# Both gated layers open with one plain pair instead of two, the token sums are taken from float32 copies, and the last normalization takes a square root

**Profiler page.** One profiled execution on the slowest core, in us unless ns is written; L12 is line 12 of the kernel. 1 busy time (PEld: TensorE's weight loads), 2 busy tenths in 40 slices (PEclk: granted clock), 3 DMA queues, 4 the chain that ended last, 5 costly groups with the idle time before them and its releaser, 6 DMA issues.

```text
span 710.6 us, 8629 instructions
## 1 busy us (share of the span) xinstructions
PE 696.2 (98%) x3136; PEld 562.3 (79%) x3136; DVE 437.2 (62%) x796; ACT 313.8 (44%) x520; POOL 333.4 (47%) x271
## 2 busy tenths in 40 slices
PE   8999999999999999999999999999999999999993
PEld 6688877787888888888888878888888887888882
DVE  5789967995894533434465598343446765363666
ACT  4466676733333633425544243452544356532022
POOL 1110588854886574684540496567534104624000
PEclk9999999999999999999999999999999999999997
DMA  8998020000101111201200201120022101200012
GB/s 305 377 246 214 1 89 2 1 1 31 59 30 59 56 49 45 90 30 60 89 30 1 89 28 33 50 84 30 30 73 61 30 1 31 86 33 1 0 43 77
DMA packets 17177, 46.99 MB, mean 66 GB/s; under 512 B 2288, under 2 KB 2544, under 8 KB 16112
## 3 DMA queue, kind: packets, MB, share of 16 engines
q1 hardware_dynamic: 16272, 40.16, 16.8%
q0 software_dynamic: 864, 6.29, 4.3%
HBM read 44.35 MB, written 2.10 MB: 65 GB/s over the span
## 4 chain that ended last, share of the span: by engine, by line
PE 89%; DVE 7%; issue 1%; DMA 1%; ACT 0%; POOL 0%; SPq 0%; ACTq 0%; DVEq 0%
PE bank L1808 27%; PE bank L1810 27%; PE bank L1809 27%; PE bank L1830 2%; PE bank L1927 1%; DVE wd_lo L1563 1%; DVE rest L1592 1%; DMA x_f<-in_xT 1%; PE bank L1951 1%; PE bank L1959 1%; PE bank L1953 1%; DVE xs_lo L1622 1%; DVE hT L1554 1%; PE bank L1866 1%; PE bank L1859 1%
## 5 line engine op out<-in xcount | busy, mean ns | idle before, releaser
L1808 PE MATMUL bank<-xT_hi,up_hi 128*128 128x512 f32 x390 | 154.2, 395 | 1.5 <-DVE xT_lo L1303 1.3
L1810 PE MATMUL bank<-xT_hi,up_lo 128*128 128x512 f32 x390 | 152.2, 390 | 0.0
L1809 PE MATMUL bank<-xT_lo,up_hi 128*128 128x512 f32 x390 | 151.9, 390 | 0.0
L544 POOL TENSOR_TENSOR up_lo<-raw,up_hi 128x1024 fp32r<-128x1024 f32 (+1 forms) x35 | 76.4, 2188 | 134.3 <-ACT up_hi L743 129.8
L1808 PEld LDWEIGHTS bank<-xT_hi,up_hi 128*128 128x128 f32 x390 | 73.2, 188 | 19.6 <-DVE up_lo L1296 1.6
L1810 PEld LDWEIGHTS bank<-xT_hi,up_lo 128*128 128x128 f32 x390 | 73.2, 188 | 15.8
L1809 PEld LDWEIGHTS bank<-xT_lo,up_hi 128*128 128x128 f32 x390 | 73.2, 188 | 15.7 <-issue 0.5
L657 POOL TENSOR_TENSOR h_lo<-hT,h_hi 128x1024 fp32r<-128x1024 f32 (+3 forms) x38 | 67.6, 1805 | 26.0 <-ACT h_hi L743 26.0
L1808 PE MATMUL bank<-wd_hi,h_hi 128*128 128x512 f32 x200 | 78.4, 392 | 0.1
L1810 PE MATMUL bank<-wd_hi,h_lo 128*128 128x512 f32 x200 | 78.0, 390 | 0.0
L1809 PE MATMUL bank<-wd_lo,h_hi 128*128 128x512 f32 x200 | 78.0, 390 | 0.0
(11 more groups left out here) (257 smaller groups left out, 1504.1 us busy)
## 6 DMA issues: line engine op xcount, KB each, us to landing
raw<-in_up_M SPq DMA_DIRECT2D x14, 512.0 KB, 3.4
wps<-in_wp POOLq DMA_DIRECT2D x6, 1024.0 KB, 11.7
raw<-in_up_F SPq DMA_DIRECT2D x11, 512.0 KB, 3.3
raw<-in_down_M SPq DMA_DIRECT2D x6, 512.0 KB, 3.4
raw<-in_w_in SPq DMA_DIRECT2D x5, 512.0 KB, 7.7
raw<-in_down_F SPq DMA_DIRECT2D x5, 512.0 KB, 3.6
raw<-in_up_E SPq DMA_DIRECT2D x10, 256.0 KB, 2.7
x_f<-in_xT SPq DMA_DIRECT2D x4, 512.0 KB, 8.0
```

What stands on the lines that cost most here:

```text
L544: pool.tensor_tensor(dst, src, hi.bitcast(F32), ALU.subtract).then_inc(S[f"w_lo{slot}"], 1)
L1808: pe.matmul(out, s_hi, m_hi, start=first, stop=False, skip_group_check=onto)
L1809: pe.matmul(out, s_hi, m_lo, start=False, stop=False, skip_group_check=onto)
L1810: return pe.matmul(out, s_lo, m_hi, start=False, stop=last, skip_group_check=onto)
```

**Old kernel.**

| what | value |
|---|---|
| time, median of 3 runs | 714.97 us (714.15 to 714.98) |
| profiled execution, its own time | 712.36 us |
| its span in the trace | 710.6 us |
| granted TensorE clock, mean | 0.995 |
| PE busy | 696.2 us (98%), 3136 matmuls |
| DVE, ACT, POOL busy | 437.2, 313.8, 333.4 us |
| chain that ended last | PE 89%, DVE 7%, issue 1%, DMA 1% |

**Reference program.**

```python
# M: the second half of the first mixer (mamba2 itself is left out)
h = res + mamba2(rmsnorm(x, ln1_w))
mlp = silu(rmsnorm(h, ln2_w) @ gate_w.T) * (rmsnorm(h, ln2_w) @ up_w.T) @ down_w.T
x = layernorm(x + h + mlp)
# F
gate = silu(x @ W_gate.T)
x = layernorm(x + (gate * (x @ W_up.T)) @ W_down.T)
# A (attention) and E (experts, shared part and routed part)
...
x = layernorm(x + layernorm(shared_out + routed_out, ln_gamma, ln_beta))
```

**Change tried.** The opening block of M and of F has one plain pair instead of two: M goes from 4, 3, 3, 4 tiles to 2, 4, 4, 4, and F from 4, 3, 4 to 2, 2, 3, 4. Two tiles of each layer thus move from the plain form to seven products. ScalarE copies each transposed token tile in float32 out of its bank (`keep`), and the four token sums are taken from these copies, half of the tokens at a time, with one subtraction each; before, they were taken from the hi and lo parts with up to three. In the openings the order of the splits, sums and weight preparations on ScalarE, VectorE and GpSimd is new, and `mix_rest` moves from M's opening to the end of its next block. In the last normalization the scale 1/sqrt comes from a ScalarE square root, a reciprocal and one correction step on VectorE, in place of an integer first guess with two correction steps. Two semaphores have new names (r1_done is dve_scale, r1_row is act_scale); these lines, and the sizes of some lists, are left out here.

```diff
 
 def plan():
 
-    blocks = [Block("M", 0, 4, False), Block("M", 4, 3, False), Block("M", 7, 3, False), Block("M", 10, 4, True),
-              Block("F", 0, 4, False), Block("F", 4, 3, False), Block("F", 7, 4, True),
+    blocks = [Block("M", 0, 2, False), Block("M", 2, 4, False), Block("M", 6, 4, False), Block("M", 10, 4, True),
+              Block("F", 0, 2, False), Block("F", 2, 2, False), Block("F", 4, 3, False), Block("F", 7, 4, True),
               Block("A", 0, 0, True, attention=True),
               Block("E", 0, 8, True)]
...
+OPENING = {"M": 2, "F": 2}
...
 def sevens(layer, tile):
 
-    return layer in "MF" and tile >= 4
+    return layer in "MF" and tile >= OPENING[layer]
 
 
 def seven_use(layer, tile):
 
     slot = tile % 2
-    return tile // 2 - 2 if layer == "M" else 5 + tile // 2 - 2
+    return tile // 2 - 1 if layer == "M" else 6 + tile // 2 - 1
...
-    xs_hi, xs_lo, part, rest = ([None] * 3 for _ in range(4))
+    xs_hi, xs_lo, part = ([None] * 3 for _ in range(3))
     e = e_t
     for i in range(3):
         part[i], _ = place(f"part{i}", [2, HALF], at=e)
         xs_lo[i], e = place(f"xs_lo{i}", [2, HALF], F32R, at=e)
-        rest[i], _ = place(f"rest{i}", [2, HALF], at=e)
+    x_half = [place("x_half0", [KD, HALF], at=mix_at + KD * D * 4)[0], place("x_half1", [KD, HALF], at=e)[0]]
+    for i in range(3):
         xs_hi[i], e = place(f"xs_hi{i}", [2, HALF], F32R, at=e)
-    part4, _ = place("part4", [KD, T], at=xT_lo_at)
-    rest4, _ = place("rest4", [KD, T], at=xT_hi_at)
+    part.append(place("part3", [2, HALF], at=e - 2 * HALF * 4)[0])
...
@@ -704,11 +706,10 @@
                         split_lo(b, i)
                     continue
                 for p in range(b.straight // 2 if b.gated else 0):
-                    if p == 0 and b.pending is not None and b.pending.layer == "SSD":
-                        mix_rest()
-                    if p == 1:
-                        prepare(b.layer, 4)
-                        prepare(b.layer, 5)
+                    if p == b.straight // 2 - 1:
+                        if p == 0:
+                            wait(pool, "xn_done", b.norm0)
+                        prepare(b.layer, b.straight)
                         for i in range(2):
                             split_lo(b, i)
                     for s in range(2):
@@ -727,14 +728,18 @@
                     else:
                         prepare(*own)
                         rest_of(*own)
+                        if b.layer == "M" and b.first == OPENING["M"]:
+                            mix_rest()
                         prepare(*heir(b.layer, b.units[-1].tile + 1))
                 elif not b.attention:
+                    if b.opening:
+                        rest_of(b.layer, b.straight)
                     for i in range(2, 4) if b.opening else ():
                         split_lo(b, i)
                     if b.opening:
-                        rest_of(b.layer, 4)
-                        rest_of(b.layer, 5)
-                        prepare(b.layer, 6)
+                        prepare(b.layer, b.straight + 1)
+                        rest_of(b.layer, b.straight + 1)
+                        prepare(b.layer, b.straight + 2)
...
+            def keep(j, tile, bk):
+
+                act.wait_ge(S["xT_lo_done"], j + 1)
+                copy(x_half[tile // 4][:, :, tok(tile % 4)], bank[bk][:, :].rearrange("p (k n) -> p k n", k=KD), "x_kept")
...
                     evac_hi(c - 4, c - 4, 7)
                 y_top(c)
+                if c >= 4:
+                    keep(c - 4, c - 4, 7)
...
+            def root(i):
+
+                n = (len(OUT_GROUPS[i - 1]) if i else 0) + (len(OUT_GROUPS[i]) if i < len(OUT_GROUPS) else 0)
+                act.wait_ge(S["dve_scale"], ROW_SCALES + i + 1)
+                act.activation(rt[:, 0:n], ve[:, 0:n], ACT.Sqrt, scale=-1.0).then_inc(S["act_scale"], 1)
...
             def sum_hi(b, i):
 
-                wait(act, f"xs_sum{i}", 1 + (b.layer == "F"))
+                wait(act, "xs_sum4", 2 * (1 + (b.layer == "F")))
                 if i == 4:
-                    copy(halves(xT_hi, 0, 1), halves(part4, 0, 1), "xs_hi_done4")
+                    wait(act, "up_mm", b.group1)
+                    copy(halves(xT_hi, 0, 1), quarters(part[3][:, :, :]), "xs_hi_done4")
                 else:
+                    if i == 3:
+                        wait(act, "xs_lo_done4", 1 + (b.layer == "F"))
                     copy(xs_hi[i - 1][:, :, :], part[i - 1][:, :, :], f"xs_hi_done{i}")
 
             def pair(b, p, following, pending=None, last_pair=False):
@@ -1038,6 +1059,8 @@
                 if ssd:
                     for i in (NT - 4, NT - 3):
                         evac_hi(i, i, 6 + i % 2)
+                    for i in (NT - 4, NT - 3):
+                        keep(i, i, 6 + i % 2)
                 elif pending is not None:
                     normalize_half(pending, 1)
                     for u in range(2):
@@ -1046,18 +1069,20 @@
                 if pending is not None:
                     for u in range(2):
                         evac_hi(b.norm0 - 2 + u, NT - 2 + u, (6 if ssd else 4) + u)
+                    for tile in range(NT - 2 if ssd else NT - 4, NT):
+                        keep(b.norm0 - NT + tile, tile, (4 if tile >= NT - 2 and not ssd else 6) + tile % 2)
                 hi_down(b, p)
                 if ssd:
                     act.wait_ge(S["x_added"], NT)
                     copy(a_hi[:, :, :], mix[:, :, :], "mixhl_hi")
-                if b.opening and p == 1:
-                    for i in range(1, 4):
-                        sum_hi(b, i)
                 last = g + 2
                 activate(b, last, 0)
                 if last_pair:
                     for i in range(2):
                         split_hi(b, i)
+                    act.wait_ge(S["up_mm"], last + 1)
+                    hi_up(b.layer, b.straight)
+                    hi_sums(b.layer, b.straight)
                 if following[0] is not None:
                     act.wait_ge(S["up_mm"], last + 1)
                     hi_up(*following[0])
...
@@ -1170,21 +1195,31 @@
                         normalize_half(b, 0)
                         for tile in range(4):
                             evac_hi(b.norm0 + tile, tile, 6 + tile % 2)
+                            for kept in (tile - 1, tile) if b.layer == "M" and tile % 2 else ():
+                                keep(b.norm0 + kept, kept, 6 + kept % 2)
                         if b.layer == "F":
                             for tile in (2, 3):
                                 hi_up("E", tile)
                     continue
                 if b.opening:
+                    sum_hi(b, 1)
+                    sum_hi(b, 2)
                     for i in range(2, 4):
                         split_hi(b, i)
                     sum_hi(b, 4)
+                    hi_up(b.layer, b.straight + 1)
+                    hi_sums(b.layer, b.straight + 1)
+                    sum_hi(b, 3)
                 if b.moe:
+                    act.preload_act_table(ACT.Sqrt)
                     act.wait_ge(S["route_done"], 1)
                     routed(0)
                     routed(1)
+                    root(0)
                     for i, group in enumerate(OUT_GROUPS):
                         for tile in OUT_GROUPS[i + 1] if i < 2 else (6, 7) if i == 2 else ():
                             routed(tile)
+                        root(i + 1)
                         act.wait_ge(S["rstd_done"], b.rstd0 + i + 1)
                         act.activation(act_spare[:, :], neg_A[:, 0:1], ACT.Copy)
                         for slot, tile in enumerate(group):
@@ -1196,10 +1231,6 @@
                     normalize_half(b, 0)
                     for tile in range(4):
                         evac_hi(b.norm0 + tile, tile, 6 + tile % 2)
-                if b.opening:
-                    for tile in (4, 5):
-                        hi_up(b.layer, tile)
-                        hi_sums(b.layer, tile)
 
...
+                if root:
+                    dve.tensor_scalar(ve[:, at], under, EPS, -4.0, ALU.add, ALU.mult).then_inc(S["dve_scale"], 1)
+                    return
                 link(dve.tensor_scalar(ve[:, at], under, EPS, RSQRT_SCALE, ALU.add, ALU.mult))
+
+            def finish_root(m, i, shifted):
+
+                y, v, w = ry[:, 0:m], ve[:, 0:m], rt[:, 0:m]
+                dve.wait_ge(S["act_scale"], ROW_SCALES + i + 1)
+                link(dve.reciprocal(y, w))
+                link(dve.tensor_tensor(w, y, y, ALU.mult))
+                link(dve.tensor_tensor(w, w, v, ALU.mult))
+                link(dve.scalar_tensor_tensor(out=y, in0=w, scalar=3.0, in1=y, op0=ALU.add, op1=ALU.mult))
+                if shifted:
+                    dve.scalar_tensor_tensor(out=shift[:, 0:m], in0=mv[:, 0:m, 0], scalar=-1.0, in1=y,
+                                             op0=ALU.mult, op1=ALU.mult).then_inc(S["rstd_done"], 1)
 
...
```

(119 more changed lines are left out.)

**Effect.** The edit cost 1.1% of the run time.

The changed kernel takes 720.67 us (median of 4 runs, 719.77 to 724.59) against 714.56 us for the kernel before; the ratio is 1.0113, with a 95% interval of 1.0089 to 1.0137. It is slower by about 6 us, where 3 us less was forecast. The profiled execution took 721.21 us, with a span of 719.5 us.

A forecast was written before the change was run, and what follows sets the result against it. The prediction took TensorE, busy 98% of the span, as the bound. From 715.0 us it took 5.6 for matmuls and 0.9 at the end, added 2.6 for openings and 0.7 for F's extra block: 711.8 us, between 707.8 and 716.0.

The forecast's parts named there:

- TensorE bounds the gated layers: In the gated layers: TensorE busy 98% of the span, the waits one matmul after another, 0.23 to 0.24 us apart.
- 24 matmuls fewer: In M and F: two tiles each change to seven products, 42 matmuls instead of 48 per tile, saving 5.6 us.
- The square root shortens the end: In the last normalization: a ScalarE square root replaces the eight-step scale; with the last two groups, about 0.9 us less.
- The extra two-tile block: In F: its early down part hides less of the last split, adding 0.7 us of waiting.
- 1.3 us of waiting in each opening: In M's and F's openings: the down pass shrinks to 11.1 us over sums and adds; estimated wait 1.3 us each.
- The strongest way to end slower: In both openings: sums still need most of 22 us, TensorE waits some 5 us each, time 718 us; slower: 0.15.

**Why the change made the kernel slower.**

The forecast was 711.8 us, between 707.8 and 716.0; 720.67 us were measured. Main cause, shown by undoing it: VectorE was told to make the remainder of the third token sum before its adds of token tiles 4 to 7, and the first seven-product tile of each layer needs banks which those adds free. TensorE stood still for 4.64 us in M and 4.49 us in F and then ran at 1.2 GHz for about 3 us, which cost another 1.5 and 1.7 us. With that one step moved behind the adds, and everything else as changed, both pauses went and the kernel took 708.28 us where the kernel before took 713.2 beside it (ratio 0.9929, interval 0.9904 to 0.9954, where the changed kernel had 1.0113).

Point by point, as the prediction went:

- TensorE bounds the gated layers, and 24 matmuls fewer are worth 24 x 0.232 = 5.6 us: right in kind, somewhat high. With the pauses removed by the moved step, M and F together took 382.6 us against 387.0 before, 4.4 us less, with 0.8 us of waiting in F's two-tile block inside: 5.2 us. Not all of that is the matmuls. With the block lists of before under all the other edits M and F took 385.9 us; against that, the new lists gained 3.2 us, or 4.1 without the waiting, and the other 1.1 us came from the copies and the new orders.
- The square root shortens the end by 0.9 us: right; 1.12 us measured from the last matmul to the last normalized tile.
- The extra two-tile block costs 0.7 us: right; 0.8 us of waiting (a 0.72 us wait for a split and 0.09 beside it).
- 1.3 us of waiting in each opening: this is the step that failed; 4.64 and 4.49 us were measured. The places were named (the third sum's remainder stands before the adds, the first tile's banks wait for the adds), but the wait was put in as a guess and not followed through the engines. Followed in M, it is: GpSimd's two splits end at 187.8 us, its weight sums for the next tile at 191.2, ScalarE's two weight roundings that wait for them at 193.0, its rounding of the third sum at 194.0, VectorE's remainder at 195.8, three adds at 197.6. TensorE had been ready at 193.1. With ScalarE's rounding of the third sum moved ahead of those weights and nothing else, the same pauses measured 0.31 and 0.67 us and the kernel took 709.01 us.
- What a pause does to TensorE's clock was not in the sum at all. The granted clock was 1.00 before M's pause and 0.54 in the 3 us after it, with the matmuls 0.43 us apart; behind the pauses of 0.31 and 0.67 us it stayed at 1.00. So each of the two long pauses cost some 6.1 to 6.2 us in all. The Trainium skill, "TensorE: Matmul & The Clock Gate", section "What's actually happening", states that the lower clock is the resting state and activity releases it; the trace agrees, with 0.54 behind 4.64 us of idleness.
- The strongest way to end slower was said to be that the token sums need most of their old 22 us while the down pass is short, that TensorE waits some 5 us in each opening, and that the time becomes 718 us. The waits and the time were close to that, but not for that reason: with VectorE's third remainder moved behind its adds, the same sums fit under the short down pass and TensorE did not wait for them. Nor were the 22 us all sums: 3.35 of them were the remainder of a down weight (wd_lo), and some 2 were products of silu(gate) and up (hT). With the two-pair block lists put back under all the other edits the kernel took 711.77 us (ratio 0.9978, interval 0.9956 to 1.0), so the copies and the new orders were not the cost either.

The sum with measured terms, between the two profiled executions: -5.2 for the matmuls and the other edits in M and F, -1.1 at the end, +9.1 for the two pauses, +3.2 for the clock behind them, +0.8 in the two-tile block, and +1.6 for a clock drop near 50 us, in a stage that the change leaves alone (below): 8.4 us of the 8.9 by which the spans differ. The medians differ by 6.1 us, since the profiled execution before (712.36 us) was quicker than its kernel's median (714.56) and the one after (721.21) a little slower than its own (720.67).

**What to carry over.**

When a kernel with one engine at 98% loses a stage that covered others' work, follow the new order of each in-order engine from the last step that the bounding engine waits for, back to its start, with the durations of the rows; an estimate per stage is not enough. A step whose result is needed late must not stand, in its engine's order, before one that frees a bank or buffer needed at once: here moving one line made a loss of 1.1% a gain of 0.7%. A long pause of TensorE can cost more than its length: here those of 4.5 and 4.6 us cost 1.5 to 1.7 us more, those of 0.31 and 0.67 us nothing more.

**What was not expected of the hardware.**

The clock also fell where TensorE had not paused. In three of the six profiled executions, the one of the changed kernel among them, it fell to half about 1 us behind a run of 16 small matmuls; a kernel has two such runs, near 48 and near 620 us. TensorE's timeline with F in blocks of 2, 3, 3, 3, the one execution where it fell behind both:

```profile
623.76 1.95 PE L1906 MATMUL bank<-fold,xn 16*128 16x8 f32 x16
...
626.67 0.58 PE L1846 MATMUL bank<-xT_lo,up_hi 128*128 128x512 f32 x1
627.05 0.63 PE L1847 MATMUL bank<-xT_hi,up_lo 128*128 128x512 f32 x1
627.48 0.63 PE L1845 MATMUL bank<-xT_hi,up_hi 128*128 128x512 f32 x1
```

Each such drop cost about 1.6 us (96 matmuls in the changed kernel took 23.3 us behind one, 21.7 before the change). The other three executions, that of the kernel before among them, passed both runs at full clock, so this differs from execution to execution; why was not tried. It very likely comes in the kernel before too and makes much of its spread: of its 26 executions beside the experiments, the nine with a mean granted clock of 0.995, which the one traced without a drop had too, took 711.9 us in the median, the twelve at 0.992 or 0.993 took 713.5, and the five at 0.990 took 714.8. Where the clock fell in those was not traced.

GpSimd and VectorE held each other up. In the changed kernel the same step of the weight sums took GpSimd 1.81 us while VectorE made a remainder beside it, from two tiles in SBUF (the on-chip memory of tiles), and 0.73 us beside VectorE's adds, which read one of their two inputs from a bank:

```profile
187.77 1.81 POOL L575 TENSOR_TENSOR rx<-raw 128x256 f32<-128x256 f32 x1
...
197.46 0.73 POOL L575 TENSOR_TENSOR rx<-raw 128x256 f32<-128x256 f32 x1
```

The first of these stands in the chain behind M's pause. VectorE can be the one that loses: its product of two SBUF tiles took 0.69 us with GpSimd idle and 1.26 us where a weight-sum step had started 0.03 us before it, and that step took its 0.73 us:

```profile
208.46 0.69 DVE L1713 TENSOR_TENSOR hT<-hT,up_odd 128x512 f32<-128x512 f32 x1
...
218.16 1.26 DVE L1713 TENSOR_TENSOR hT<-hT,up_odd 128x512 f32<-128x512 f32 x1
```

The Trainium skill, "GPSIMD Engine Reference", section "1. Specifications", states that the two share their interfaces to SBUF and that VectorE instructions with two SBUF inputs contend there; the remainder and the product are such instructions, the adds are not, and these rows agree.
